# Where a head's softmax sums are turned and inverted in a convolution-attention kernel

### Which function is being tuned?

```python
def _L0_conv_ref(x, in_proj_w, in_proj_b, out_proj_w, out_proj_b):
    xs = x.reshape(b, c, s).transpose(0, 2, 1)
    qkv = xs @ in_proj_w.T + in_proj_b
    q, k, v = jnp.split(qkv, 3, axis=-1)          # each to (b, 12, s, 64)
    ...
    scores = jnp.einsum('bhqd,bhkd->bhqk', q, k) / jnp.sqrt(jnp.float32(D_HEAD))
    attn = jax.nn.softmax(scores, axis=-1)
    out = jnp.einsum('bhqk,bhkd->bhqd', attn, v)
    out = out.transpose(0, 2, 1, 3).reshape(b, s, c)
    return (out @ out_proj_w.T + out_proj_b)...

x = x + _L0_conv_ref(_gn(x), ...)                 # _gn: 32 groups, eps 1e-5
```

### Which lines change?

TensorE turns `part` in step 1 behind the values' matmuls and ahead of that step's half chain (before: behind it). VectorE adds up `den` and inverts it at the start of step 1, ahead of the addition to `sums` (before: in step 2, ahead of that step's addition).

```diff
@@ VectorE @@
                 last = n < N and b + 1 < B and pair == PAIRS - 1
+                if hd and t == 1:
+                    dve.wait_ge(part_turned, hd)
+                    nc.vector.tensor_reduce(den[:], ps_m[0:BLOCKS, 0:P].rearrange("c (b k) -> c k b", k=BLOCK), AX_X,
+                                            ALU.add).then_inc(den_done, 1)
+                    dve.wait_ge(den_done, hd)
+                    wait(dve, inv_out, 16 * (hd - 1))
+                    nc.vector.reciprocal(inv_row[:], den[:]).then_inc(inv_copied, 1)
                 if t == 7 and hd + 1 < HEADS:
                     copy_maxima(hd + 1)
@@
                     if c:
                         read_chain(c)
-                if hd and t == 2:
-                    dve.wait_ge(part_turned, hd)
-                    nc.vector.tensor_reduce(den[:], ps_m[0:BLOCKS, 0:P].rearrange("c (b k) -> c k b", k=BLOCK), AX_X,
-                                            ALU.add).then_inc(den_done, 1)
-                    dve.wait_ge(den_done, hd)
-                    wait(dve, inv_out, 16 * (hd - 1))
-                    nc.vector.reciprocal(inv_row[:], den[:]).then_inc(inv_copied, 1)
@@ TensorE @@
                     if s >= LAG:
                         values(s - LAG)
+                    if hd and t == 1:
+                        pe.wait_ge(part_done, hd)
+                        nc.tensor.transpose(ps_m[0:BLOCKS, 0:P], part[:], ident[:]).then_inc(part_turned, 1)
                     if c:
                         run_chain(c, js[0:1])
@@
                     if c:
                         run_chain(c, js[1:])
-                if hd and t == 1:
-                    pe.wait_ge(part_done, hd)
-                    nc.tensor.transpose(ps_m[0:BLOCKS, 0:P], part[:], ident[:]).then_inc(part_turned, 1)
```

### What does the profiler show before the change?

The page is one execution under the profiler, slowest core; times in us unless marked ns, Lnnn a source line. Parts: engine busy times, 40 slices in busy tenths (PEclk is TensorE's granted clock), DMA queues, the critical chain, the costliest instruction groups (busy, mean ns, idle before and its releaser), DMA issues.

```text
span 3695.6 us, 43699 instructions
## 1 busy us (share of the span) xinstructions
PE 3538.8 (96%) x15200; PEld 2771.4 (75%) x15200; DVE 2972.7 (80%) x2803; ACT 2376.9 (64%) x2614; POOL 2361.0 (64%) x1168
## 2 busy tenths in 40 slices
PE   7999899999999999999999999999999999999998
PEld 5666677777777777777777777777777777777776
DVE  6888888888788887888888887888888888887783
ACT  4767766667666666666666657666676666665662
POOL 2666666666666666666666666666666666666663
PEclk9999999999999999999999999999999999999998
DMA  3332333333323333233323433333333333322343
GB/s 104 102 96 88 107 129 106 124 105 123 123 97 135 117 134 100 100 129 116 130 92 109 138 115 120 106 105 133 115 124 105 106 134 114 121 91 95 116 157 121
DMA packets 187641, 423.15 MB, mean 115 GB/s; under 512 B 25760, under 2 KB 35872, under 8 KB 187424
## 3 DMA queue, kind: packets, MB, share of 16 engines
q1 hardware_dynamic: 187424, 420.38, 33.6%
HBM read 326.18 MB, written 93.72 MB: 114 GB/s over the span
## 4 chain that ended last, share of the span: by engine, by line
PE 68%; DVE 13%; ACT 11%; issue 6%; DMA 1%; POOL 0%; SPq 0%; ACTq 0%; POOLq 0%; DVEq 0%
PE ps_c L893 22%; PE ps_m L923 10%; PE ps_s L1004 7%; PE ps_s L1006 7%; PE ps_o L956 7%; PE ps_o L953 7%; PE ps_c L911 6%; ACT work L654 4%; DVE sums L813 4%; DVE nmx L740 3%; ACT work L665 2%; ACT ph L658 1%; ACT qa L597 1%; ACT ka L597 1%; DVE xl L702 1%
## 5 line engine op out<-in xcount | busy, mean ns | idle before, releaser
L550 POOL TENSOR_TENSOR pl<-work,ph 128x1024 fp32r<-128x1024 f32 x768 | 1872.9, 2439 | 1239.9 <-DVE sums L813 670.6
L654 ACT ACTIVATE work<-ps_s 128x1024 f32<-128x1024 f32 x768 | 788.6, 1027 | 826.5 <-PE ps_s L1006 818.7
L740 DVE TENSOR_REDUCE nmx<-ps_m 128x1 f32<-128x1024 f32 x764 | 932.8, 1221 | 321.6 <-PE ps_m L923 321.4
L813 DVE TENSOR_TENSOR sums<-sums,work 128x1024 f32<-128x1024 f32 x576 | 889.6, 1544 | 123.3 <-ACT work L654 122.9
L658 ACT ACTIVATE ph<-work 128x1024 fp32r<-128x1024 f32 x768 | 815.9, 1062 | 24.3
L923 PE MATMUL ps_m<-ka,qa 128*128 128x512 f32 x1528 | 507.4, 413 | 86.9 <-DVE nmx L740 48.5
L1004 PE MATMUL ps_s<-qa,ka 128*128 128x512 f32 x1536 | 508.0, 412 | 18.4 <-DMA qb<-max_row 17.1
L953 PE MATMUL ps_o<-ph,v 128*128 128x512 f32 x1536 | 485.2, 397 | 6.6 <-DVE work L833 4.9
L956 PE MATMUL ps_o<-pl,v 128*128 128x512 f32 x1536 | 482.3, 395 | 5.3 <-POOL pl L550 5.3
L1006 PE MATMUL ps_s<-qb,kb 65*128 65x512 f32 x1536 | 486.3, 398 | 0.0
L893 PE MATMUL ps_c<-xh,wqk_h 128*128 128x512 f32 x1152 | 454.3, 394 | 10.6 <-DVE xl L702 8.4
(11 more groups left out here) (143 smaller groups left out, 4549.9 us busy)
## 6 DMA issues: line engine op xcount, KB each, us to landing
w_h<-wo_hi_scratch SPq DMA_DIRECT2D x86, 384.0 KB, 4.3
w_l<-wo_lo_scratch SPq DMA_DIRECT2D x86, 384.0 KB, 5.2
wqk_h<-w_hi_scratch SPq DMA_DIRECT2D x84, 384.0 KB, 4.1
wqk_l<-w_lo_scratch SPq DMA_DIRECT2D x84, 384.0 KB, 4.5
work<-inv_scratch SPq DMA_DIRECT2D x96, 256.0 KB, 3.6
o_scratch<-oh SPq DMA_DIRECT2D x94, 256.0 KB, 2.0
o_scratch<-ol SPq DMA_DIRECT2D x94, 256.0 KB, 2.3
work<-x_dram SPq DMA_DIRECT2D x90, 256.0 KB, 3.1
```

The source lines that it names most:

```text
L550: nc.gpsimd.tensor_tensor(pl[:, s % 2, :], p_f[:, s % 2, :], ph[:, s % PH, :].bitcast(F32), ALU.subtract).then_inc(p_lo, 1)
L654: nc.scalar.activation(p_f[:, s % 2, :], ps_s[:], ACT.Exp, scale=SCALE).then_inc(p_exp, 1)
L740: nc.vector.tensor_reduce(nmx[:, hd % 2, m:m + 1], bank[:], AX_X, ALU.max, negate=True).then_inc(max_done, 1)
L813: nc.vector.tensor_tensor(sums[:], p_f[:, (s - 1) % 2, :] if t == 1 else sums[:], p_f[:, s % 2, :], ALU.add).then_inc(p_sum, 1)
```

### How long did it take before?

| | |
|---|---|
| median of 3 runs | 3699.81 us |
| the profiled execution's own time | 3697.62 us |
| its span | 3695.6 us |
| TensorE matmul busy | 3538.8 us, 96% |
| VectorE busy | 2972.7 us, 80% |
| ScalarE busy | 2376.9 us, 64% |
| GpSimd busy | 2361.0 us, 64% |
| mean granted TensorE clock | 0.992 of full speed |
| chain that ended last | TensorE 68%, VectorE 13%, ScalarE 11%, issue 6% |

### What was predicted before the run?

The prediction took TensorE, busy for 96% of the span, to bound the kernel. 21 us recovered from the reciprocal wait minus 7 us for late partial sums gave 14 us gained: 3686 us, range 3668 to 3705.

### Faster or slower?

The kernel needs nearly the same time, 0.26% more.

| | before | after |
|---|---|---|
| median | 3699.26 us (10 runs, 3696.79 to 3702.19) | 3708.18 us (10 runs, 3706.68 to 3711.27) |
| ratio, 95% interval | | 1.0026 [1.0018, 1.0035] |
| profiled execution's own time, span | 3697.62 us, 3695.6 us | 3708.26 us, 3706.3 us |
| TensorE matmul busy | 3538.8 us | 3541.3 us |
| VectorE busy | 2972.7 us | 2932.0 us |

What follows compares the result with a forecast made beforehand.

Steps and rivals of the forecast that it cites:

- the wait for the reciprocal: Next head's first score matmuls, in a head's step 2, wait for VectorE's reciprocal: 35.9 us idle TensorE, the gain's ceiling.
- the moved work fits into VectorE's dead time in step 1: Addition and reciprocal, about 0.65 us, precede step 1's addition, which should end nearly as early, after GpSimd's subtraction.
- 60% of 35.9 us, 21 us, would come home: Step 2: part of TensorE's idle time for the reciprocal that the change was counted to recover.
- this way: Where ScalarE's exponential sets step 2's addition, the maximum ends no earlier and TensorE stops one matmul group later.
- the late heads would cost 7 us, half of 2 us in each of 7: Step 1: in 7 heads the turn waits for part, uncovered by the half chain; 7 us loss counted.
- The way named for a slower kernel: Later step 1 addition delays GpSimd and output addition; TensorE loses 0.25 us in each of 96 heads; slower given 0.13.

### Why was the prediction wrong?

The forecast was 3686 us, 14 us faster; the kernel took 3708.18 us, 8.9 us slower (ratio 1.0026 [1.0018, 1.0035]).

A head has eight steps, 0 to 7; the third step of the prediction is step 2.

**The main cause of the outcome** is a new wait in seven of the 96 heads (the second head of the fifth pair in images 1 to 7, called the late heads here). The turn now stands ahead of the half chain (nine projection matmuls, about 2.1 us), and in these heads VectorE delivers the partial sums, `part`, 1.9 us or more after TensorE has ended the values' matmuls; TensorE waits 14.9 us in seven waits, where the half chain had covered all but 1.0 us. With the new order in these heads alone the kernel took 3707.65 us against 3699.62 us; with it in all others it took 3701.82 us, level with the kernel before (1.0004 [0.9995, 1.0013]). In the other heads the change gave nothing measurable back to set against it.

**That the wait for the reciprocal would go:** right. It was 35.9 us of idle TensorE and is no longer in the list of waits.

**That the moved work fits into VectorE's dead time in step 1:** right. Measured from that step's first score matmul, the addition to `sums` in step 1 started 0.58 us later on the mean over 95 heads and ended 0.07 us later (0.01 us earlier in the median head). What sets its end is GpSimd's subtraction: it ended 1.08 us after that subtraction in the median head of both kernels, and the addition takes 1.15 us at its shortest. The Trainium skill, SBUF — State Buffer, section "SBUF: two separate sides", says that VectorE and GpSimd share one port pair under an exclusive lock, and that a VectorE operation with two SBUF inputs falls under it against a GpSimd operation that reads SBUF. The addition has two such inputs, the subtraction reads SBUF, and the 1.08 us in both traces agree.

**That 60% of 35.9 us, 21 us, would come home:** this step failed, and it is the one that the forecast rested on. Nothing measurable came home. VectorE was freed of 59.5 us of work ahead of step 2's addition, and that addition's wait for ScalarE's exponential grew from 21.3 to 84.1 us over heads 1 to 95 (10.7 us of this in the late heads). The maximum behind it ended no earlier, and TensorE stopped at step 3's first maximum tile (53.0 us, 22.4 before) in place of step 2's (21.8 us, 48.2 before). The prediction named this way and gave it 40%; the trace before already had more to say, since in the head that it was worked out on VectorE waited 0.25 us for the exponential at that addition, as it did in 58 of 95 heads: there the reciprocal in front of it was not what it waited for. Over all heads, that addition started more than 0.1 us after the exponential's end in only 37 of 95, by 11 us together, and no more than these 11 us of VectorE's lateness were there to be taken. The change took them, but the first maximum then started 0.11 us later behind the addition in the median head, which used them up; why it does is open. That ScalarE holds most of the rest is shown: 0.40 us less of ScalarE's copying ahead of that exponential took 25.0 us off the kernel with the new order (with the late heads left in the old one) and 15.7 us off the kernel before, and the new order was then 6.8 us ahead.

**That the late heads would cost 7 us, half of 2 us in each of 7:** the count and the price of one wait were right: seven heads waited 2.1 us each on the mean. What the kernel lost by it is less sharp. In the trace these heads grew by 13.0 us together, from 1.25 to 3.06 us each; by the medians the new order in these heads alone made the kernel 8.0 us slower (95% interval 5.2 to 11.8), and the two kernels with the new order that differ in these heads alone lie 6.4 us apart (3708.18 and 3701.82 us). So the 7 us was about right by the medians and too little by the trace; with no gain against it, it is the loss.

**The way named for a slower kernel,** a later addition in step 1 that holds GpSimd and the output addition back by 0.65 us, gave 3710 us, close to the time by luck, for it is not what happened: measured from step 1's first score matmul, the output addition ended 0.05 us later on the mean and GpSimd's subtraction of that step started 0.08 us later, and in the median head neither came later.

### What carries over to other kernels?

A wait on the busiest engine is worth what the next wait behind it leaves: before its total is counted as gain, follow the chain one tile further and ask what the freed engine will then wait for; if it already waits for a third engine, the gain can go into that wait, as the 59.5 us of freed VectorE did here. A wait that is moved ahead of work which covered it must be priced in the rare iterations with extra work, not in the usual one: here 7 of 96 heads made the loss. Such heads can keep the old order: with it in these seven alone the kernel was level with the one before.

### What did the runs show of the hardware?

Two operations of VectorE on a 128 x 1 operand took 1.20 and 1.22 us each in the late head's step 0, ahead of `part`. In the kernel before they take 0.159 and 0.219 us at their shortest, in the kernel's start, where GpSimd has nothing running, and 1.216 and 1.224 us in the median of 8. In the timeline of the late head after, `g_diff` ends at 842.60, 0.03 us after GpSimd's subtraction (840.17 + 2.40), and `g_sq` at 843.85, 0.02 us after the one that follows (842.53 + 1.30). Read so, this is the wait for GpSimd again, on operands of one column, and by an estimate from these times (1.20 - 0.159 + 1.22 - 0.219) it is about 2 us of the lateness of `part` in these heads. By the same section of the Trainium skill's SBUF — State Buffer, whichever of the two operations starts first has the shared port pair for its whole instruction, and the other one blocks; the trace agrees with these two rows. No run took this wait away, so its share in the lateness is not shown by experiment.
